# A fused attention, MLP and low-rank kernel: A tables gathered in the layout that TensorE contracts, instead of gathered by rank and transposed

## The chip, the cores and the metric

One core of one Trainium2 chip. The metric is the device time of one execution in microseconds, the median of the runs. [...]

## The reference

x has 32 sequences of 32 tokens of 512 channels. Four blocks follow one another, each adds to x: paged attention with 32 query and 8 key heads, a gated MLP with a low-rank addition per sequence, a low-rank layer per sequence, and a dense layer with a low-rank addition per sequence. The last three, cut to what matters:

```python
# MLP: F = 1376, RANK = 16, SCALE = 0.5; per sequence b the tables A[i[b]], B[i[b]]
def lora_add(base, inp, A, B):
    t = jnp.einsum('bri,bni->bnr', A[0][lora_indices], inp)
    return base + jnp.einsum('bor,bnr->bno', B[0][lora_indices], t) * SCALE
gate = lora_add(jnp.einsum('bnh,fh->bnf', x, W_gate), x, A_gate, B_gate)
up = lora_add(jnp.einsum('bnh,fh->bnf', x, W_up), x, A_up, B_up)
act = jax.nn.silu(gate) * up
x = x + lora_add(jnp.einsum('bnf,hf->bnh', act, W_down), act, A_down, B_down)
# second: rank 16, tables chosen by adapter_ids
x = x + jnp.einsum('bnr,bor->bno', jnp.einsum('bni,bri->bnr', x, B[adapter_ids]), A[adapter_ids])
# third: rank 32, lora_A of shape (5, 512, 32) chosen by labeler_index
low = jnp.einsum('bsi,bir->bsr', x, lora_A[labeler_index])
x = x + jnp.einsum('bsi,oi->bso', x, W) + jnp.einsum('bsr,or->bso', low, lora_B_w) * 0.5
```

## The kernel before

Four stages stand one behind the other, each a block of five instruction streams (one an engine) that starts when all engines have left the block ahead: the projections (`project_qkv`), attention (`attend`), the output projection (`project_out`), and the last three layers (`tail`). x is kept in SBUF with the channels on the partitions, in four chunks of 128, for all 1024 tokens.

`tail` runs twice, for 512 tokens (16 sequences) each, `body(0, True)` and then a loop of one turn. In each half: the first low-rank product of x with the A tables of gate and up; eleven gates (`gate(h, first, f)`, one for each 128 of the padded 1408 hidden columns), each with 24 products of x with the gate and up weights (every fp32 operand is split into an upper part and a rest, by ScalarE and VectorE, and multiplied as three products, `product3`), then the low-rank B tables (L1315); after each gate but the first the low-rank product of the hidden columns one gate back (`t_down`, L1326); the down product over eleven chunks of 128 rows, whose weights SP loads into two buffers (`load_down`, L1203), ScalarE copies (L1439) and VectorE subtracts (L1504); the second layer (L1372, L1379); the third (L1387, products with its weights, L1403).

The tables per sequence are picked from HBM by indirect DMAs that POOL issues (`gather`, L1114). For eight sequences (or four, with rank 32) one gather brings 128 rows, sequence by rank on the partitions, with the channels along the row. That is the layout that the B tables need. The A tables are contracted over channels, so they need the channels on the partitions: TensorE transposes each chunk of 128x128 by the identity into PSUM (`transposes`, L1281), four chunks in a step, and ScalarE copies a step out (`copy_out`, L1422) into `gu_t`, `dn_t`, `b2_t` or `a3_t`. The list `TR` has 16 steps a half: four for gate and up, six for down, two for the second layer, four for the third. The first six (`FIRST_TR`) stand at the opening of the half, ahead of everything else on TensorE and ScalarE; the other ten one behind each gate:

```python
for k in range(FIRST_TR):
    transposes(h, first, k)
...
for f in range(FCH):
    gate(h, first, f)
    if FIRST_TR + f < TR_N:
        transposes(h, first, FIRST_TR + f)
    if f >= 1:
        t_down(h, first, f - 1)
```

The gathers go into four `rows` buffers; for the first half they are issued during `project_out`. `b2` and `a3` come into the same buffers as soon as the transposes have read them (`tail_tr`), and the gathers for the second half at the end of the first, then the B tables `b_gu`. SP's order in a half is written out by hand: gate weights `w_gu` (512 KB, L1098) as the lower parts of an earlier load are done, then the down weights.

## Time and profile before

| | us |
|---|---|
| median of 3 runs | 1506.84 |
| lowest, highest | 1504.74, 1507.27 |
| the profiled execution, its own time | 1513.58 |
| its span, first to last instruction | 1511.7 |
| TensorE busy in the span | 1448.6 |
| VectorE busy | 1026.9 |
| ScalarE busy | 910.1 |
| POOL busy | 723.2 |

Times in the rows are microseconds from the start of the span of that one profiled execution. `tail` starts at about 1177 us, its second half at 1344. A row of the chain of waits tells what the last instruction depended on; a row of the timeline gives the idle time of the engine before an instruction and what ended it. PEclk is TensorE's granted clock as a share of its full 2.4 GHz; a DMA share of 1.00 means that all 16 engines were busy.

### The profile page before, as it was taken

To read this page: it belongs to the slowest core of one execution; us is meant where nothing else is said; L and a number is where in the kernel's file an instruction comes from. 1 tells how busy PE (TensorE), PEld (TensorE's weight loads), DVE (VectorE), ACT (ScalarE), POOL (GpSimd) and SP (SyncE) were. 2 spreads that over 40 slices of the span, in tenths; PEclk is the share of its full clock that TensorE was granted. 3 is DMA by queue.
4 is the path that set the end of the run, shared out by engine and by line. 5 is a ranking of instruction groups with operands and counts; after the bars stand their busy time and mean duration, and the time that the engine had idled before them with its cause. 6 is when DMAs were issued, how large, how long until landed. Compare 5 with 4: busy or idle time off the path is not lost. (4 is left out here: it accounts for less than half of the span.)

```text
span 1511.7 us, 31471 instructions
## 1 busy us (share of the span) xinstructions
PE 1448.6 (96%) x9132; PEld 1294.0 (86%) x9132; DVE 1026.9 (68%) x2333; ACT 910.1 (60%) x2158; POOL 723.2 (48%) x1009
## 2 busy tenths in 40 slices
PE   5999999989999999999999999989999999999998
PEld 4778888879999999999999999978888788778886
DVE  8989999538999999889998898853322332243223
ACT  5878888647888888788877787743320332123221
POOL 7556565556777877777777777510000022000100
PEclk9999999999999999999999999999999999999999
DMA  5224243487888888988888888765220433432211
GB/s 162 85 84 166 85 154 124 144 303 247 271 274 281 274 277 289 295 260 274 276 265 266 274 284 257 289 248 217 117 83 0 168 112 117 137 105 73 95 56 49
DMA packets 191454, 284.80 MB, mean 188 GB/s; under 512 B 15650, under 2 KB 151074, under 8 KB 185379
## 3 DMA queue, kind: packets, MB, share of 16 engines
q1 hardware_dynamic: 163490, 184.15, 37.5%
q0 software_dynamic: 27904, 99.90, 19.3%
q8 instruction: 33, 0.54, 0.2%
q14 instruction: 27, 0.21, 0.0%
HBM read 239.95 MB, written 44.04 MB: 188 GB/s over the span
## 5 line engine op out<-in xcount | busy, mean ns | idle before, releaser
L841 PE MATMUL ps<-probs_t,v_pages 128*128 128x128 f32 x2048 | 274.5, 278 | 9.3 <-ACT probs_new_t L878 7.2
L841 PEld LDWEIGHTS ps<-probs_t,v_pages 128*128 128x128 f32 x2048 | 251.7, 194 | 14.2 <-ACT probs_new_t L878 8.3
L892 ACT ACTIVATE probs<-probs,low 128x544 f32<-128x544 f32 x256 | 192.0, 750 | 111.3 <-DVE low L936 110.3
L929 DVE TENSOR_TENSOR k_lo<-k_pages,k_hi 128x576 fp32r<-128x576 f32 x256 | 198.2, 775 | 49.2 <-ACT k_hi L869 49.2
L114 PE MATMUL ps<-k_hi,q_lo 128*128 128x272 f32 x512 | 172.0, 336 | 15.6 <-DVE k_lo L929 8.0
L936 DVE CUSTOM_DVE_ANT_0 probs<-ps,mask 128x544 f32<-128x544 f32 x256 | 182.7, 714 | 0.0
L869 ACT ACTIVATE k_hi<-k_pages 128x576 fp32r<-128x576 f32 x256 | 170.6, 668 | 12.9 <-DMA k_pages<-in_k_pages 12.1
L923 DVE TENSOR_SCALAR probs<-probs,inv 128x544 f32<-128x544 f32 x256 | 149.3, 583 | 38.3 <-PE ps L116 4.6
L114 PE MATMUL ps<-w_qkv_hi,x_lo 128*128 128x512 f32 x384 | 159.6, 416 | 11.6 <-POOL w_qkv_lo L597 10.3
L215 POOL DMA_INDIRECT v_pages<-in_v_rows,v_rows_now x128 | 131.1, 1024 | 58.5 <-issue 30.4
L202 POOL DMA_INDIRECT k_pages<-in_k_pages,k_rows_now x128 | 131.0, 1024 | 55.1 <-issue 29.3
L877 ACT ACTIVATE probs_t<-ps 128x512 f32<-128x512 f32 x256 | 147.8, 577 | 14.2 <-PE ps L829 14.1
L826 PE MATMUL ps<-consts,probs 128*128 128x128 f32 x1024 | 155.2, 275 | 0.0
L613 POOL TENSOR_TENSOR turned<-m 128x512 f32<-128x512 f32 x80 | 103.1, 1289 | 102.7 <-ACT normed L453 67.0
L116 PE MATMUL ps<-w_qkv_lo,x_hi 128*128 128x512 f32 x384 | 151.6, 395 | 0.0
L115 PE MATMUL ps<-w_qkv_hi,x_hi 128*128 128x512 f32 x384 | 151.0, 393 | 0.0
L116 PE MATMUL ps<-k_lo,q_hi 128*128 128x272 f32 x512 | 150.3, 294 | 0.0
L115 PE MATMUL ps<-k_hi,q_hi 128*128 128x272 f32 x512 | 150.0, 293 | 0.0
L778 POOL TENSOR_TENSOR q_lo<-q,q_hi 128x128 fp32r<-128x128 f32 x256 | 136.4, 533 | 20.5
L776 POOL CAST q_hi<-q 128x128 fp32r<-128x128 f32 x256 | 112.3, 439 | 31.7 <-PE ps L116 12.4
L826 PEld LDWEIGHTS ps<-consts,probs 128*128 128x128 f32 x1024 | 123.6, 141 | 0.3 <-DVE probs L923 0.2
L114 PEld LDWEIGHTS ps<-k_hi,q_lo 128*128 128x128 f32 x512 | 98.4, 192 | 21.0 <-issue 12.2
(135 smaller groups left out, 3235.6 us busy)
## 6 DMA issues: line engine op xcount, KB each, us to landing
k_pages<-in_k_pages SPq DMA_DIRECT2D x384, 128.0 KB
q_scratch<-k_pages SPq DMA_DIRECT2D x8, 2048.0 KB, 7.3
q<-q_scratch SPq DMA_DIRECT2D x32, 512.0 KB
o_scratch<-o_t SPq DMA_DIRECT2D x32, 512.0 KB
o_in<-o_scratch SPq DMA_DIRECT2D x16, 1024.0 KB, 8.8
w_qkv<-in_w_qkv SPq DMA_DIRECT2D x11, 1024.0 KB, 8.9
w_gu<-in_w_gu SPq DMA_DIRECT2D x22, 512.0 KB, 4.0
k_pages<-k_scratch SPq DMA_DIRECT2D x64, 128.0 KB
```

Source lines behind the costliest of these rows:

```text
L114: nc.tensor.matmul(dst, ll, rh, start=start, stop=False)
L115: nc.tensor.matmul(dst, lh, rh, start=False, stop=False)
L116: return nc.tensor.matmul(dst, lh, rl, start=False, stop=stop)
L778: nc.gpsimd.tensor_tensor(q_lo[slot][:, :], q[n][:, h, :], q_hi[slot][:, :], ALU.subtract)\
L826: nc.tensor.transpose(ps[:, (4 + b) * BANK + c * P:(4 + b) * BANK + c * P + P], src[:, CHUNK[c]:CHUNK[c] + P], ident)
L841: nc.tensor.matmul(dst, vg[n][:, c, h * D:h * D + D], pt[b][:, c, :], start=(c == 0), stop=False)
L869: nc.scalar.activation(k_hi[j % RING][:, :, :], kg[n][:, :, h, :], ACT.Copy).then_inc(k_hi_done, 1)
L877: nc.scalar.activation(pt[b][:, :, :].rearrange("p c x -> p (c x)"), bank(ps, 4 + b), ACT.Copy)
L892: nc.scalar.activation(p[:, :], p[:, :], ACT.Exp, bias=low[b][:, 0:1], scale=-1.0, accum_out=tot[b][:, :]).then_inc(exp_done, 1)
L923: nc.vector.tensor_scalar(p[:, :], p[:, :], inv[j % 2][:, 0:1], None, ALU.mult).then_inc(prob_done, 1)
L929: nc.vector.tensor_tensor(k_lo[j % RING][:, :, :], kg[n][:, :, h, :], k_hi[j % RING][:, :, :], ALU.subtract)\
L936: nc.vector.tensor_tensor_reduce(out=pr[j % PROBS][:, :].rearrange("p (g x) -> p g x", g=2), in0=score_banks(j), in1=mask[j // HK][:, :].r ...
```

## The change

The A tables are laid out in HBM by the rows that are contracted: for each table entry 128 rows (one a partition), each with all chunks and ranks of that partition. A gather brings the tables of one sequence into a staging tile `stage[n][:, b, :]`; there are 16 sequences a half, so 16 gathers for a table of a half. ScalarE copies from the staging tile into the same `gu_t`, `dn_t`, `b2_t`, `a3_t` as before (`arrange`). The transposes, their PSUM steps and the `rows` buffers are gone. The 16 steps (`ARRANGE`) have the third layer ahead of the second; the first four of the first half stand at the end of `project_out`, those of the second half ahead of the splits of x, the two next ones behind the first two weight splits. `a_gu` and `a3` share one staging tile, `a_down` and `b2` the other, so POOL waits on `arranged` before it gathers into one again. The index table is worked out for each sequence and partition (`ia`), and the integer input grows from 312 to 400 columns.

```diff
-GATHERS = ([("a_gu", 2 * HID, g) for g in range(GPH)] + [("a_down", FPAD, g) for g in range(GPH)]
-           + [("b2", HID, GPH + g) for g in range(GPH)] + [("a3", HID, 2 * GPH + g) for g in range(GPH3)])
...
+A_TABLES = {"a_gu": (2 * CH, RANK), "a_down": (FCH, RANK), "b2": (CH, RANK), "a3": (CH, R3)}
+SEQ_H = BATCH // 2
+STAGE_W = [2 * CH * RANK, FCH * RANK]
...
-                    nc.vector.tensor_scalar(t["i3"][:, :], ints[:, I_L3:I_END], float(R3), col(C_R32), ALU.mult, ALU.add)
+                    nc.vector.tensor_scalar(t["ia"][:, :], ints[:, I_A1:I_END], float(P), col(C_PART), ALU.mult, ALU.add)
...
                 gather_index(nc, pool, t, tf, 0)
-                for n in range(2 * GPH):
-                    gather_rows(nc, pool, a, tf, n)
+                gather_table(nc, pool, a, tf, "a_gu")
+                gather_table(nc, pool, a, tf, "a_down")
...
                 with act.Fori(1, HK // 2) as it:
                     body(it, False)
+                for k in range(GU_STEPS):
+                    arrange(nc, act, tf, 0, k)
...
+STEP_CH = 4
+ARRANGE = ([("a_gu", g, c) for g in range(GPH) for c in range(0, 2 * CH, STEP_CH)]
+           + [("a_down", g, c) for c in range(0, FCH, STEP_CH) for g in range(GPH)]
+           + [("a3", g, 0) for g in range(GPH3)] + [("b2", g, 0) for g in range(GPH)])
+GU_STEPS = 2 * CH // STEP_CH * GPH
+STAGE = {"a_gu": (0, 1), "a_down": (1, 1), "a3": (0, 2), "b2": (1, 2)}
...
-        "rows": [sb(f"rows{n}", [P, width]) for n, width in enumerate(ROW_WIDTHS)],
...
+        "stage": [sb(f"stage{n}", [P, SEQ_H, width]) for n, width in enumerate(STAGE_W)],
...
-def gather_rows(nc, pool, a, tf, n):
-
-    table, width, col = GATHERS[n]
-    gather(nc, pool, a, tf, tf["rows"][ROW_BUF[n]][:, 0:width], table, col, tf["rows_in"][ROW_BUF[n]])
+def gather_table(nc, pool, a, tf, table):
+
+    chunks, rank = A_TABLES[table]
+    n = STAGE[table][0]
+    at = 2 * GPH + {"a_gu": 0, "a_down": 0, "b2": 1, "a3": 2}[table] * SEQ_H
+    for b in range(SEQ_H):
+        gather(nc, pool, a, tf, tf["stage"][n][:, b, 0:chunks * rank], table, at + b, tf["stage_in"][n])
+
+
+def arrange(nc, act, tf, h, k, dn_t=None, b2_t=None):
+
+    table, g, c = ARRANGE[k]
+    chunks, rank = A_TABLES[table]
+    n, use = STAGE[table]
+    size = min(STEP_CH, chunks - c)
+    dst = {"a_gu": tf["gu_t"], "a_down": dn_t, "a3": tf["a3_t"], "b2": b2_t}[table][g]
+    seqs = P // rank
+    if g == 0 and c == 0:
+        act.wait_ge(tf["stage_in"][n], (h * 2 + use) * SEQ_H * 16)
+    nc.scalar.activation(
+        dst[:, c:c + size, :].rearrange("p c (b r) -> p c b r", r=rank),
+        tf["stage"][n][:, g * seqs:(g + 1) * seqs, c * rank:(c + size) * rank].rearrange("p b (c r) -> p c b r", r=rank),
+        ACT.Copy).then_inc(tf["arranged"], 1)
...
-                        pool.wait_ge(tr_done, h * TR_N)
-                        for n in range(2 * GPH):
-                            gather_rows(nc, pool, a, tf, n)
+                        pool.wait_ge(arranged, h * AR_N)
+                        gather_table(nc, pool, a, tf, "a_gu")
+                        gather_table(nc, pool, a, tf, "a_down")
...
-                    for n in range(2 * GPH, len(GATHERS)):
-
-                        before = max(m for m in range(n) if ROW_BUF[m] == ROW_BUF[n])
-                        pool.wait_ge(tr_done, h * TR_N + done_after([before], FCH))
-                        gather_rows(nc, pool, a, tf, n)
+                    pool.wait_ge(arranged, h * AR_N + GU_STEPS)
+                    gather_table(nc, pool, a, tf, "a3")
+                    pool.wait_ge(arranged, h * AR_N + done_after("a_down", FCH))
+                    gather_table(nc, pool, a, tf, "b2")
...
                 def body(h, first):
-                    for k in range(FIRST_TR):
-                        transposes(h, first, k)
                     for g in range(GPH):
                         dst = t_bank(h, first, T_GU + g)
-                        pe.wait_ge(tr_out, h * TR_N + done_after([g], 2 * CH))
+                        pe.wait_ge(arranged, h * AR_N + done_after("a_gu", 2 * CH, g))
...
                         gate(h, first, f)
-                        if FIRST_TR + f < TR_N:
-                            transposes(h, first, FIRST_TR + f)
...
                 def body(h, first):
-                    for k in range(FIRST_TR):
-                        copy_out(h, first, k)
                     if not first:
 
+                        act.wait_ge(t_mm, h * T_MM)
                         act.wait_ge(gate_mm, h * FCH)
+                    for k in range(GU_STEPS if first else 0, GU_STEPS):
+                        place(h, k)
                     for c in range(CH):
                         nc.scalar.activation(x_hi[:, c, :], t["x"][:, c, bass.ds(h * HALF, HALF)], ACT.Copy)\
                           .then_inc(x_hi_done, 1)
                     for f in range(2):
                         split_gate(h, first, f)
+                    for k in range(GU_STEPS, FIRST_AR):
+                        place(h, k)
...
+    def by_row(w):
+
+        n, rank, width = w.shape
+        return w.reshape(n, rank, width // P, P).transpose(0, 3, 2, 1).reshape(n * P, -1)
...
-        "b2": c(x["L2_cond_B"].reshape(-1, HID)),
+        "b2": c(by_row(x["L2_cond_B"])),
```

TensorE at the opening of the second half, before, from the last products of the first (`ps` is PSUM, `consts` holds the identity, `t` and `b` are the third layer's B side, `x_t` is x). The waits in brackets are semaphores; steps that read alike are left out.

```order
L1403 MATMUL ps<-t,b 128x512 x3
L1408 UNCONDITIONAL_BRANCH
L1281 MATMUL ps<-consts,rows 128x128 [waits tail_tr_out,rows_in0]
L1281 MATMUL ps<-consts,rows 128x128 x3
L1281 MATMUL ps<-consts,rows 128x128 [waits tail_tr_out]
L1281 MATMUL ps<-consts,rows 128x128 [waits tail_tr_out,rows_in1]
L1281 MATMUL ps<-consts,rows 128x128 [waits tail_tr_out,rows_in2]
L1281 MATMUL ps<-consts,rows 128x128 [waits tail_tr_out,rows_in3]
L1338 MATMUL ps<-x_t,gu_t 128x256 [waits tail_tr_out,t_done]
L1338 MATMUL ps<-x_t,gu_t 128x256 x7
```

The same place in the changed kernel (L1351 is L1338 of before).

```order
L1414 MATMUL ps<-t,b 128x512 x3
L1419 UNCONDITIONAL_BRANCH
L1351 MATMUL ps<-x_t,gu_t 128x256 [waits arranged,t_done]
L1351 MATMUL ps<-x_t,gu_t 128x256 x7
L116 MATMUL ps<-x_half_hi,w_gu_lo 128x512 [waits xh_lo,acc_added,w_gu_lo]
```

The six transpose steps are gone; the product of x with the A tables now waits for ScalarE's copies (`arranged`).

POOL in the loop of the second half, before (the tables are named by their HBM tensors: `in_a_gu`, `in_a_down`, `in_b_gu`, `in_b` for b2, `in_a` for a3).

```order
L1114 DMA rows<-in_a_gu,tail_rows_now 128x1024 [waits tail_idx,tail_tr]
L1114 DMA rows<-in_a_gu,tail_rows_now 128x1024
L1114 DMA rows<-in_a_down,tail_rows_now 128x1408 x2
L1114 DMA b_gu<-in_b_gu,tail_rows_now 128x2816 [waits gate_mm]
L1114 DMA rows<-in_b,tail_rows_now 128x512 [waits tail_tr] x2
L1114 DMA rows<-in_a,tail_rows_now 128x512 [waits tail_tr] x4
L1114 DMA b_dn<-in_b_down,tail_rows_now 128x512 [waits acc_mm]
```

The same place in the changed kernel.

```order
L1133 DMA stage<-in_a_gu,tail_rows_now 128x128 [waits tail_idx,arranged]
L1133 DMA stage<-in_a_gu,tail_rows_now 128x128 x15
L1133 DMA stage<-in_a_down,tail_rows_now 128x176 x16
L1133 DMA b_gu<-in_b_gu,tail_rows_now 128x2816 [waits gate_mm]
L1133 DMA stage<-in_a,tail_rows_now 128x128 [waits arranged]
L1133 DMA stage<-in_a,tail_rows_now 128x128 x15
L1133 DMA stage<-in_b,tail_rows_now 128x64 [waits arranged]
L1133 DMA stage<-in_b,tail_rows_now 128x64 x15
L1133 DMA b_dn<-in_b_down,tail_rows_now 128x512 [waits acc_mm]
```

Four gathers ahead of the second half's B tables became 32, and the third layer's gathers moved ahead of the second's.

## Rows read from the trace of the kernel before

**Rows 1.** The page, part 1: busy us, share of span, instructions by engine.
```profile
PE 1448.6 (96%) x9132; PEld 1294.0 (86%) x9132; DVE 1026.9 (68%) x2333; ACT 910.1 (60%) x2158; POOL 723.2 (48%) x1009
```

**Rows 2.** Windows, first half's gates: us, busy by engine, PEclk, DMA share, GB/s.
```profile
1195.00:1282.00 87.00, 86.45 (x406) 72.62 (x405) 26.00 (x33) 26.73 (x43) 15.00 (x17) 1.00 0.33 97
```

**Rows 3.** The chain that ended last, openings of both halves and gates: start, us.
```profile
1176.80 2.96 PE ps L1281 x12
...
1181.74 6.91 PE ps L1338 x32
...
1203.51 0.44 PE ps L1281 x4
...
1212.02 0.33 PE ps L1281 x3
...
1279.88 0.60 ACT gated L1458
...
1344.04 0.45 PE ps L1281 x4
...
1347.78 6.91 PE ps L1338 x32
```

**Rows 4.** Timeline of PE at the first opening: start, us, instruction, [idle before <-releaser].
```profile
1176.80 3.53 PE L1281 MATMUL ps<-consts,rows 128*128 128x128 f32 x16 [2.84 <-PEq L990]
```

**Rows 5.** Window of the first opening; columns as in Rows 2.
```profile
1177.00:1180.00 3.00, 3.00 (x15) 2.63 (x15) 0.00 (x0) 1.40 (x3) 1.89 (x3) 0.51 0.74 229
```

**Rows 6.** The chain that ended last, down stage of the first half.
```profile
1286.61 6.46 DMA w_dn<-in_w_down
1293.10 0.64 ACT w_dn_hi L1439
...
1294.51 0.50 PE ps L114
```

**Rows 7.** Timeline of PE, then of ACT, down stage of the first half.
```profile
1294.51 0.50 PE L114 MATMUL ps<-hidden_hi,w_dn_lo 128*128 128x512 f32 x1 [1.21 <-DVE w_dn_lo L1504]
...
1300.34 0.63 ACT L1439 ACTIVATE w_dn_hi<-w_dn 128x512 fp32r<-128x512 f32 x1 [2.09 <-PE ps L116]
```

**Rows 8.** Windows in the down stages of the first and of the second half.
```profile
1283.00:1287.00 4.00, 4.00 (x19) 3.31 (x18) 0.98 (x2) 0.63 (x1) 0.00 (x0) 1.00 1.04 424
...
1456.00:1460.00 4.00, 4.00 (x19) 3.34 (x18) 0.69 (x1) 1.23 (x2) 0.00 (x0) 1.00 0.43 116
```

**Rows 9.** Timeline of DVE at the second opening.
```profile
1344.08 0.69 DVE L1518 TENSOR_TENSOR x_t<-x_t,ps 128x512 f32<-128x512 f32 x1 [0.17 <-PE ps L1403]
...
1348.96 2.50 DVE L1511 TENSOR_TENSOR x_half_lo<-x_t,x_half_hi 128x512 fp32r<-128x512 f32 x4 [4.19 <-ACT x_half_hi L1448]
...
1351.46 2.36 DVE L1498 TENSOR_TENSOR w_gu_lo<-w_gu,w_gu_hi 128x1024 fp32r<-128x1024 f32 x2
```

**Rows 10.** Groups by line and form, tail: busy us, mean ns | idle before.
```profile
L1464 ACT ACTIVATE hidden_hi<-gated 128x512 fp32r<-128x512 f32 x22 | 13.9, 633 | 2.0 <-DVE gated L1530 2.0
...
L1422 ACT ACTIVATE gu_t<-ps 128x512 f32<-128x512 f32 x16 | 9.3, 593 | 50.7 <-PE ps L1281 50.7
```

**Rows 11.** Timeline of POOL in the tail.
```profile
1178.74 0.94 POOL L1114 DMA_INDIRECT b_gu<-in_b_gu,tail_rows_now  x1 [0.30 <-issue]
...
1272.57 0.97 POOL L1114 DMA_INDIRECT rows<-in_a_gu,tail_rows_now  x1 [22.69 <-PE ps L1281]
1273.84 1.05 POOL L1114 DMA_INDIRECT rows<-in_a_gu,tail_rows_now  x1 [0.30 <-issue]
```

**Rows 12.** The page, part 5: gathers of 128 rows in the attention stage.
```profile
L202 POOL DMA_INDIRECT k_pages<-in_k_pages,k_rows_now x128 | 131.0, 1024 | 55.1 <-issue 29.3
```

**Rows 13.** DMA issues, 1179.5 to 1182 us: KB each, median us to landing.
```profile
b_gu<-in_b_gu,tail_rows_now POOLq DMA_INDIRECT x1, 11.2
```

**Rows 14.** DMA queues, 400 to 960 us: packets, MB, share of 16 engines.
```profile
q1 hardware_dynamic: 113868, 83.29, 49.5%
```

**Rows 15.** Gathers into tile rows: us to landing.
```profile
DMA to landing us min/median/max: 3.2/4.3/13.5
```

More of the change, by code:

```diff
@@ L1105, in gather_index @@
     nc.gpsimd.tensor_copy(idx[:, GPH:2 * GPH], t["i2"][:, bass.ds(h * GPH, GPH)])
-    nc.gpsimd.tensor_copy(idx[:, 2 * GPH:], t["i3"][:, bass.ds(h * GPH3, GPH3)]).then_inc(tf["idx_done"], 1)
+    for n in range(3):
+        at = 2 * GPH + n * SEQ_H
+        last = nc.gpsimd.tensor_copy(idx[:, at:at + SEQ_H], t["ia"][:, bass.ds(h * SEQ_H + n * BATCH, SEQ_H)])
+    last.then_inc(tf["idx_done"], 1)
     pool.wait_ge(tf["idx_done"], h + 1)
@@ L1131, in tail @@
         DN_N = FCH + CH
-        rows, w_gu = tf["rows"], tf["w"]
+        w_gu = tf["w"]
         w_hi = [sb(f"w_gu_hi{n}", [P, 2, CH, P], F32R) for n in range(2)]
@@ L1169, in tail @@
         ident = t["c"][:, C_ID:C_ID + P]
[L1173 to L1183 removed]
+        AR_N = len(ARRANGE)
+        done_after = lambda table, c=0, g=GPH3: max(k for k, (m, g0, c0) in enumerate(ARRANGE) if m == table and c0 <= c and g0 <= g) + 1
+        FIRST_AR = done_after("a_down", 0)
+        LATER_AR = {k - FIRST_AR + (k >= done_after("a_down", FCH)): k for k in range(FIRST_AR, AR_N)}
+        assert max(LATER_AR) < FCH
         T_GU, T_DN, T_2, T_3, T_N = 0, GPH, 2 * GPH, 3 * GPH, 3 * GPH + 1
@@ L1238, in body @@
                     if not first:
-                        for n in range(len(rows)):
-                            pool.wait_ge(rows_in[n], h * ROW_BUF.count(n) * 16)
+                        for n in range(2):
+                            pool.wait_ge(stage_in[n], h * 2 * SEQ_H * 16)
                         pool.wait_ge(b_gu_in, h * GPH * 16)
@@ L1271, in _ @@
             def _(pe):
-                def transposes(h, first, k):
-                    n, c0, chunks = TR[k]
-                    if c0 == 0:
-                        buf = ROW_BUF[n]
-                        pe.wait_ge(rows_in[buf], (h * ROW_BUF.count(buf) + ROW_BUF[:n].count(buf) + 1) * 16)
-                    if not first or k >= 2:
-                        pe.wait_ge(tr_out, h * TR_N + k - 1)
-                    for c in range(chunks):
-                        last = nc.tensor.transpose(ps[:, k % 2 * BANK + c * P:k % 2 * BANK + c * P + P],
-                                                   rows[ROW_BUF[n]][:, (c0 + c) * P:(c0 + c) * P + P], ident)
-                    last.then_inc(tr_done, 1)
                 def t_bank(h, first, k):
@@ L1412, in _, with place @@
             def _(act):
-                def copy_out(h, first, k):
-                    n, c0, chunks = TR[k]
-                    act.wait_ge(tr_done, h * TR_N + k + 1)
-                    if k == 0 and not first:
-                        act.wait_ge(acc_mm, h * A_N)
-                    if n == A3[0]:
+                def place(h, k):
+                    if ARRANGE[k][0] == "a3":
                         act.wait_ge(t_mm, h * T_MM + T_GU + GPH)
-                    nc.scalar.activation(TR_TO[n][:, c0:c0 + chunks, :].rearrange("p c x -> p (c x)"),
-                                         bank(ps, k % 2, chunks * P), ACT.Copy).then_inc(tr_out, 1)
+                    arrange(nc, act, tf, h, k, dn_t, b2_t)
                 def split_gate(h, first, f):
@@ L1460, in body @@
                             split_gate(h, first, f + 2)
-                        if FIRST_TR + f < TR_N:
-                            copy_out(h, first, FIRST_TR + f)
+                        if f in LATER_AR:
+                            place(h, LATER_AR[f])
                         act.wait_ge(hid_done, h * FCH + f + 1)
@@ L1592, in laid_out @@
     ints[:, I_L2:I_L3] = i32(x["itok_B_4_50"]).reshape(-1, GRP).T[part // RANK]
-    ints[:, I_L3:I_END] = i32(x["itok_B_0_2"]).reshape(-1, GRP3).T[part // R3]
+    for at, name in ((I_A1, "itok_B_2_6"), (I_A2, "itok_B_4_50"), (I_A3, "itok_B_0_2")):
+        ints[:, at:at + BATCH] = i32(x[name])[None, :]
     consts = np.zeros((P, C_END), np.float32)
```

45 lines of the change are left out of this document (18 added, 27 removed).

## The prediction

> **What bounds the kernel now.** I read the page's busy shares first, then the windows of the last stage, then the chain of waits with its idle times. TensorE is busy 96% of the span [rows 1], and in the gates of the last stage's first half 86.45 of 87.00 us, while VectorE and ScalarE work 26.00 and 26.73 us there and the DMA engines a third of the time [rows 2]. The chain of waits goes through TensorE alone there. So any matmul taken from TensorE in this stage shortens the run, as long as what feeds it still comes in time. The transposes of the A tables are such matmuls. They stand on the chain at three kinds of place: at the opening of the first half from 1176.80 to 1181.74, at the opening of the second from 1344.04 to 1347.78, and behind ten gates of each half as a piece of 0.44 us (four chunks) or 0.33 us (three) [rows 3]. The reader should also see three waits near them. TensorE sits idle 2.84 us at the block border before the first opening [rows 4], and its granted clock over the next 3 us is 0.51, that is the lower level, 1.2 GHz [rows 5]. In the first half's down product one weight load takes 6.46 us to land [rows 6], and TensorE idles 1.21 us for it [rows 7], at a time when the DMA engines move 424 GB/s; the same stage of the second half needs 116 [rows 8].
>
> **The change part by part.**
>
> *Transposes behind the gates.* Each half loses ten pieces: eight of 0.44 and two of 0.33 us [rows 3], 3.52 + 0.66 = 4.18 us. Nothing else ends there: TensorE's idle time in the whole stretch is 0.55 us [rows 2]. Two halves: **8.36 us**, all on the path.
>
> *Second opening.* 24 transposes and two waits for ScalarE's copies go. The product of x with the A tables starts at 1344.04 where it started at 1347.78: **3.74 us** [rows 3]. What is late next is VectorE: before, it ends its additions to x at 1344.08 + 0.69 = 1344.77, then waits 4.19 us for the upper parts of x, which stood behind the copies in ScalarE's queue [rows 9]. Now ScalarE has those parts done during the last products, so VectorE goes on at 1344.77. From there four lower parts of x and the first of two lower parts of the weights take 2.50 + 1.18 = 3.7 us, to 1348.5; the product of 6.91 us would end at 1344.04 + 6.91 = 1350.95. The gate finds its operands 2.5 us ahead. All four times move together, so I take the 3.74 in full.
>
> *First opening.* The four copies for the first tables move into the output stage, where ScalarE has nothing left to do (50.7 us of idle time stand before these copies now, most of it there [rows 10]). So 1181.74 - 1176.80 = 4.94 us go [rows 3]. But the lower clock does not go. It follows the idle time at the block border, which stays. Over 3.0 us at 0.51, and 0.2 before them, 1.6 us of full-speed work are lost [rows 5]; before, the transposes and their waits bore that, now the product does. Gain: 4.94 - 1.6 = 3.3 us. The ends are 4.9 (the clock is up) and 1.7 (it stays down for as long again). I take 3.3, as the rows show it.
> Then the gates' B tables may be late. Their second gather is issued at 1178.74 [rows 11] and lands 11.2 us later [rows 13], at 1189.9. They are wanted after the first gate's 24 products. Twelve products take 0.63 + 2.09 = 2.72 us [rows 7], so 24 take 5.44, and the moment is 1176.80 + 6.91 + 1.6 + 5.44 = 1190.8. The margin is 0.9 us, but the third gate's weight load, which follows the lower parts of the first, comes forward into this burst; its 0.5 MB at 424 GB/s [rows 8] are 1.2 us. I charge 0.3 us (ends 0 and 2). Together: **3.0 us**.
>
> *ScalarE.* 32 copies from PSUM at 593 ns become 32 from SBUF that read 16 or 32 elements at a time; the nearest row is 633 ns for as many elements from SBUF [rows 10]. Ends: 0.59, and three times that if the short runs cost. Even 1.8 us for ten copies adds 12 us to 26.73 in 87 us of gates [rows 2]. Cover: TensorE's own work; price of the copies on the path: nothing.
>
> *POOL and DMA.* In place of 10 gathers a half there are 64 of 128 rows in four groups of 16 (512, 704, 512 and 256 bytes a row), beside the six for the B tables that stay. Gathers follow each other 1273.84 - 1272.57 = 1.27 us apart [rows 11]; in the attention stage 128-row gathers of 1 KB rows take 1024 ns on POOL [rows 12], so the price is of the rows' number, which is the same. The first 32 come in the output stage and have most of it. In a half, the group for b2 waits for the copy in gate 3 (counted from 0) and is wanted at gate 9, six gates of 8.51 - 0.44 = 8.07 us later [rows 3]: 16 x 1.27 = 20.3 us and a landing of 13.5 at the most [rows 15] fit into 48. Behind it in POOL's queue stand the gathers for the down product's B tables, wanted later still. For the second half, POOL now waits for the last copy of the first (gate 10's activation at 1279.88 less 7.2 saved by then, plus two ScalarE steps: 1273.9). Then 32 gathers and two for the gates' B tables: the last is issued at 1273.9 + 33 x 1.27 = 1315.8 and lands 11.2 us on, at 1327.0. It is wanted at 1347.78 + 6.91 + 5.44 - 12.1 = 1348.0. Slack: 21 us. So the gathers cost nothing on the path as long as one takes less than (1348.0 - 11.2 - 1273.9) / 33 = 1.9 us.
> The Trainium skill ("DMA: Bandwidth & Descriptors", sections "Rules for kernel authors" and "Anatomy of one DMA — SWDGE (gpsimd) path") speaks against this: small transfers should be coalesced, under 64 KB one pays mostly overhead, and a DMA of this path costs about 2.0 us plus its bytes at 436 GB/s. By that rule, if they went end to end, a gather of 64 KB would be an estimated 2.15 us, the second half would wait 33 x 0.24 = 8 us, and the run would be near 1498. The trace speaks against it here: gathers issued 1.27 us apart [rows 11] land 3.2 us or more after their issue [rows 15], so they overlap.
>
> *The down product of the first half.* Before, the large gathers for the second half, B tables among them, fall into this stage as one burst [rows 8]. Now the small ones trickle through it and the B tables come after it, at about 1314, when the down product is over. A packet of 0.73 KB costs 0.495 x 560 us x 16 / 113868 = 39 ns of one engine [rows 14], so 128 packets on 16 engines 0.31 us in each 1.27: a quarter of the DMA, beside 0.43 that the stage needs [rows 8]. That leaves room, so I expect the 1.21 us of idle time [rows 7] to go: **1.2 us** (ends 0 and 1.2; worse is a rival).
>
> *Elsewhere.* A longer integer table at the start (45 KB, at 424 GB/s 0.1 us) and a wider index computation on VectorE: under 0.2 us, no gain.
>
> **Sum.** 8.36 + 3.74 + 3.0 + 1.2 = 16.3 us. The profiled execution took 1513.58 us (span 1511.7), so it would take 1497.3. It stands 6.7 us above the median of the three runs, 1506.84; the stages are the same, so I take the 16.3 from the median: **1490.5 us**.
>
> **The rivals.**
> (a) *The trickle slows the down product's weight loads.* Two buffers take turns; a load that lands L us after its issue, plus 1.41 us of split (1293.10 to 1294.51 [rows 6]), has to fit into two products of 2.72. The limit is L = 4.03. The burst gave 6.46 once. At 5.25, midway, each of nine later chunks loses (5.25 + 1.41 - 5.44) / 2 = 0.6 us: 5.5 us, and the 1.2 is not gained: 1497.2 us. At 6.46 for all it is 10.9 us: 1502.6. Against it: the DMA share worked out above, 0.7.
> (b) *The change doesn't do what it says at the gates:* with the pieces gone TensorE waits for something else as long. 16.3 - 8.36 = 7.9 us are left: 1498.9. Against it: all others are busy a third of the time [rows 2].
> (c) *Slower: the gathers do not overlap.* If the next is served only when the last has landed, each takes at least 3.2 us [rows 15]. The B tables of the second half then land at 1273.9 + 33 x 3.2 + 11.2 = 1390.7, 42.7 us after they are wanted; net 26.4 us slower: 1533.2. It decides from 1.9 us a gather, and from 2.4 the whole gain is lost. For it: so many gathers in a row stand nowhere in this trace. Against it: [rows 11, 12].
>
> **How the numbers follow.** What I forecast: 0.76; its own range is 1487.5 (clock up, a low median) to 1495.1 (lower clock for longer, 2 us for the B tables, no 1.2). (a) 0.10, (b) 0.05, (c) 0.06; 0.03 for a loss that eats the gain by chance. A measurement of this kernel can tell about 0.2%, 3 us, from no change. Faster: 0.76 + 0.10 + 0.05 = 0.91; same 0.03; slower 0.06. The range goes from 1487 to 1498, which takes in the midway case of (a).
>
> **What would show it.** Right: the product of x with the A tables first on TensorE after both openings; gates 8.07 us apart where they were 8.51; the granted clock still near 0.5 for 3 us at the first opening, and little or no wait for the B tables there; no wait for a weight load in the first down product; POOL's gathers 1.27 us apart and over by about 1317. Wrong: a wait of TensorE for the tables' copies or B tables at the second opening, weight loads that land after more than 4 us, or gates still 8.5 us apart.

## The result, and the profile after the change

The changed kernel takes 1494.65 us (median of five runs, 1488.52 to 1498.96) against 1506.84 us of the kernel before (five runs, 1504.65 to 1509.50): ratio 0.9909, 95% interval 0.9884 to 0.9933, that is 10 to 17.5 us less. The ratios here and below are not those of the two medians (0.9919 here), but the medians' ratio lies in each interval. The forecast was 1490.5 us and 16.3 us of gain. The profiled execution took 1495.53 us, span 1493.7.

TensorE's busy time, page part 1 (to [rows 1]; TensorE is PE in the rows, its weight loads PEld, VectorE DVE, ScalarE ACT, GpSimd POOL and SyncE SP):

```profile
PE 1433.2 (96%) x9008; PEld 1278.4 (86%) x9008; DVE 1028.2 (69%) x2333; ACT 911.2 (61%) x2158; POOL 835.0 (56%) x1121
```

124 matmuls are gone and TensorE is busy 15.4 us less, while POOL is busy 112 us more. The chain of waits in the gates of the first half (to [rows 3]; start, us):

```profile
1204.86 1.73 PE ps L1330 x8
1206.59 0.86 PE ps L1341 x4
...
1212.94 1.73 PE ps L1330 x8
```

The product with the B tables (L1330) is followed at once by that of the gated values (L1341); the 0.44 us between them is gone and gates are 8.08 us apart. TensorE still has next to no idle time there, and VectorE and ScalarE are as lightly loaded as in [rows 2]. This is the window of the gates from the second one on (us, busy by engine, PEclk, DMA share, GB/s):

```profile
1191.70:1274.00 82.30, 81.76 (x365) 68.36 (x364) 26.65 (x34) 26.70 (x43) 28.91 (x32) 1.00 0.23 76
```

The first opening, timeline of TensorE (to [rows 4]; start, length, line, what ended the idle time before):

```profile
1174.51 8.66 PE L1351 MATMUL ps<-x_t,gu_t 128*128 128x256 f32 x32 [2.84 <-PEq L992]
...
1189.30 1.99 PE L1330 MATMUL ps<-t_gu,b_gu 128*128 128x256 f32 x8 [0.65 <-DMA b_gu<-in_b_gu,tail_rows_now]
```

then that of POOL (to [rows 11]):

```profile
1175.21 1.45 POOL L1133 DMA_INDIRECT b_gu<-in_b_gu,tail_rows_now  x1 [140.02 <-POOLq L992]
1176.96 0.94 POOL L1133 DMA_INDIRECT b_gu<-in_b_gu,tail_rows_now  x1 [0.30 <-issue]
```

and its windows (to [rows 5]):

```profile
1174.00:1177.00 3.00, 2.49 (x6) 2.08 (x7) 2.04 (x5) 2.51 (x5) 1.48 (x2) 0.53 0.47 146
1177.00:1180.00 3.00, 3.00 (x14) 2.56 (x14) 3.00 (x5) 2.98 (x5) 2.40 (x2) 0.90 0.92 318
```

The product of x with the A tables is the first thing on TensorE. The idle 2.84 us and the lower clock behind them (0.53 in the first window, near the lower level of 1.2 GHz) stayed, so it takes 8.66 us where it took 7.07 in the kernel before; and the gates' B tables come 0.65 us late. Their second gather is issued 2.45 us behind the opening, 0.5 us later than before (1178.74 - 1176.80 = 1.94), as the first takes 1.45 us on POOL in place of 0.94. The second opening, timelines of TensorE and VectorE (to [rows 3, 9]):

```profile
1330.31 3.59 PE L1414 MATMUL ps<-t,b 128*128 128x512 f32 x8
1333.74 7.07 PE L1351 MATMUL ps<-x_t,gu_t 128*128 128x256 f32 x32
...
1346.10 1.89 PE L1330 MATMUL ps<-t_gu,b_gu 128*128 128x256 f32 x8
```

```profile
1334.54 2.53 DVE L1519 TENSOR_TENSOR x_half_lo<-x_t,x_half_hi 128x512 fp32r<-128x512 f32 x4
1336.99 2.35 DVE L1506 TENSOR_TENSOR w_gu_lo<-w_gu,w_gu_hi 128x1024 fp32r<-128x1024 f32 x2
```

Nothing stands between the last product (L1414) and the next (L1351), and no idle time is noted on any row. VectorE's 4.19 us wait of [rows 9] is gone; the first half of its w_gu_lo pair ends at about 1338.2, and the product at 1340.5.

The down product of the first half, timeline of TensorE, and two windows in it (to [rows 7, 8]):

```profile
1272.64 1.13 PE L1341 MATMUL ps<-gated,dn_t 128*128 128x256 f32 x4 [0.54 <-DVE gated L1538]
...
1303.57 3.61 PE L1372 MATMUL ps<-t_dn,b_dn 128*128 128x256 f32 x16
```

```profile
1279.00:1283.00 4.00, 4.00 (x20) 3.30 (x19) 0.96 (x2) 1.26 (x2) 2.98 (x4) 1.00 0.58 178
1283.00:1287.00 4.00, 4.00 (x19) 3.33 (x18) 1.12 (x2) 0.63 (x1) 3.16 (x3) 1.00 0.39 116
```

No row between the two shows idle time, and the DMA engines move 116 to 178 GB/s where the burst of [rows 8] moved 424. What replaced the burst, timeline of POOL (to [rows 11]):

```profile
1273.19 0.96 POOL L1133 DMA_INDIRECT stage<-in_a_gu,tail_rows_now  x1 [22.32 <-ACT b_t L1156]
1274.46 0.94 POOL L1133 DMA_INDIRECT stage<-in_a_gu,tail_rows_now  x1 [0.30 <-issue]
...
1315.89 1.19 POOL L1133 DMA_INDIRECT b_gu<-in_b_gu,tail_rows_now  x1 [0.30 <-issue]
```

33 steps in 42.7 us, 1.29 us each. The copies on ScalarE cost about the same from SBUF in short runs as they did from PSUM, 619 against 593 ns ([rows 10]; group of instructions: busy us, mean ns):

```profile
L1156 ACT ACTIVATE gu_t<-stage 128x512 f32<-128x512 f32 x16 | 9.3, 619 | 0.0
```

### The profile page after: what moved, and what is told of

Its sections match the earlier page's. It is cut to its first block and busy times, and to the rows that moved or that the text cites. A ratio compares the mean times of both kernels' runs of the same rounds, so it can differ in the third digit from the quotient of the medians.

```text
span 1493.7 us, 31423 instructions
## 1 busy us (share of the span) xinstructions
PE 1433.2 (96%) x9008; PEld 1278.4 (86%) x9008; DVE 1028.2 (69%) x2333; ACT 911.2 (61%) x2158; POOL 835.0 (56%) x1121
## 5 line engine op out<-in xcount | busy, mean ns | idle before, releaser
L871 ACT ACTIVATE k_hi<-k_pages 128x576 fp32r<-128x576 f32 x256 | 170.6, 668 | 12.0 <-DMA k_pages<-in_k_pages 11.2
```

Of the source, the lines that this page charges most:

```text
L871: nc.scalar.activation(k_hi[j % RING][:, :, :], kg[n][:, :, h, :], ACT.Copy).then_inc(k_hi_done, 1)
```

## The experiments

Each kernel is the changed one with one edit. The times of e1 to e4 come from one chip and one set of runs of the kernel before (1507.7 us), those of e5 to e7 from another (1506.7), those of e8 and e9 from a third (1510.74).

**e1 and e2: both kernels once more.** No edit. Expected of e1:

> The kernel before once more, unedited, as the profile and the times that the others of this call are held against. Its profile: gates 8.51 us apart, both openings as in the rows ahead of the prediction, ratio 1.000 within the spread of its runs (about 0.2%). If its profiled time comes out near its median and not 6.7 us above it, the 18 us between the first two profiles held some 2 us from ahead of the tail that are no effect of the change.

and of e2:

> The changed kernel once more, unedited. By the sum of the prediction (16.3 us, all of it in the tail) the ratio is 0.989 and the tail of its profile, from the first matmul of the opening to the end, is 15 to 17 us shorter than that of the kernel before in this call. If part of the gain is lost again, as the first pair of medians (12.2 us) leaves room for, the ratio is 0.992 and some stretch ahead of the tail is longer than in the kernel before by the 4 us that are missing.

Measured: e1 1508.19 us, ratio 1.0005 (0.9985 to 1.0024), profiled span 1502.5; e2 1492.22 us, ratio 0.9916 (0.9886 to 0.9945), span 1490.3. The timelines of TensorE, first of e1, then of e2:

```profile
1168.06 4.31 PE L1281 MATMUL ps<-consts,rows 128*128 128x128 f32 x20 [2.84 <-PEq L990]
...
1172.99 7.07 PE L1338 MATMUL ps<-x_t,gu_t 128*128 128x256 f32 x32
...
1185.38 1.89 PE L1315 MATMUL ps<-t_gu,b_gu 128*128 128x256 f32 x8
```

```profile
1172.04 8.70 PE L1351 MATMUL ps<-x_t,gu_t 128*128 128x256 f32 x32 [2.84 <-PEq L992]
...
1186.07 1.89 PE L1330 MATMUL ps<-t_gu,b_gu 128*128 128x256 f32 x8
```

The tail can be cut at starts that both kernels have: the opening, the first product with the gates' B tables, the last product of the gates' down tables, the product with the down B tables, the last group of products of the half (L1403, L1414 after), the second half's first product with the gates' B tables, and the end of the span. The second opening is counted from that last group. In us, from the timelines:

| stretch | before, two profiles | after, two profiles | gain | forecast |
|---|---|---|---|---|
| first opening to first B product | 17.18, 17.32 | 14.79, 14.03 | 2.4 and 3.3 | 3.0 |
| to the gates' last product, first half | 87.28, 87.27 | 83.34, 83.20 | 3.9 and 4.1 | 4.2 |
| to the product with the down B tables | 32.42, 31.82 | 30.93, 30.90 | 1.5 and 0.9 | 1.2 |
| to the last product of the half | 26.77, 26.72 | 26.74, 26.74 | 0.0 | 0 |
| last group to the second half's first B product | 19.56, 19.56 | 15.79, 15.79 | 3.8 | 3.7 |
| to the end of the span | 151.7, 151.8 | 147.6, 147.6 | 4.1 | 4.2 |
| the tail | 334.9, 334.4 | 319.2, 318.3 | 15.7 and 16.2 | 16.3 |

So the tail repeats within 1 us, and the gain in it is 15.7 to 16.2 us. What does not repeat lies ahead of it: the tail starts at 1176.80 and 1168.06 us in the two profiles of the kernel before, at 1174.51 and 1172.04 in those after. So of the 18 us between the first two spans 2.3 are no effect of the change in the tail. Part of it can be seen in windows of the earlier stages, which the change leaves as they were. First e1, then e2:

```profile
80.00:90.00 10.00, 7.37 (x37) 5.76 (x36) 9.32 (x20) 7.96 (x23) 7.15 (x6) 1.00 0.01 2
640.00:650.00 10.00, 9.41 (x81) 9.39 (x82) 7.56 (x20) 6.94 (x17) 7.74 (x15) 1.00 0.64 188
```

```profile
80.00:90.00 10.00, 7.32 (x28) 5.58 (x27) 8.55 (x18) 5.34 (x15) 6.36 (x5) 0.83 0.01 2
640.00:650.00 10.00, 7.86 (x53) 7.80 (x54) 5.87 (x17) 5.40 (x13) 6.72 (x15) 0.83 0.62 188
```

In the same stretch the granted clock is 1.00 in one profile and 0.83 in the other, with far fewer matmuls in the 10 us. In the first pair it is the other way round: 0.83 in both windows before the change, 1.00 in both after it. The clock does not account for all of it, as that profile with 1.00 reaches the tail at 1174.51, later than e2 with 0.83. The expectation's second reading (ratio 0.992, and a stretch ahead of the tail longer after the change) fits e2's ratio and this pair (1168.06 against 1172.04), and is reversed in the first pair. Over all nine profiles with the changed tail, the experiments' included, it starts between 1167.31 and 1174.51, within the 1168.06 to 1176.80 of the kernel before but for 0.8 us. That speaks for scatter between executions, not for an effect of the change; what makes up the scatter stays open.

**e3: dead transposes back on TensorE.**

```diff
+                def idle_transposes(k):
+                    for c in range(min(4, TR_CHUNKS[k])):
+                        nc.tensor.transpose(ps[:, k % 2 * BANK + c * P:k % 2 * BANK + c * P + P], ident, ident)
+
+                TR_CHUNKS = [4] * 8 + [3] * 2 + [4] * 6
...
+                    for k in range(6):
+                        idle_transposes(k)
...
+                        if 6 + f < 16:
+                            idle_transposes(6 + f)
```

The first loop stands at each opening, the second behind gate f.

> The changed kernel with the 124 transposes put back on TensorE at their old places, of the identity into a bank that nobody reads, with no new wait; the tables still come through the staging tile and ScalarE. Theory of the sum (TensorE sets the gates and both openings): 8.36 us come back at the gates (8.07 us apart become 8.5), and 24 x 0.108 = 2.6 us at each opening, 13.5 us in all, so the ratio rises from 0.989 to 0.998. Rival b of the prediction (something else sets the gates, and what is gained comes from the waits alone): gates 8.08 us apart as in the changed kernel, ratio within 0.2% of the changed kernel's. If only the gates answer and not the openings, it is 8.4 us and 0.9945.

Measured: 1507.78 us, ratio 1.0011 (0.9989 to 1.0032); the profiled tail is 331.5 us. By the times the whole gain is gone, somewhat more than the 0.998 expected. By the profiled tail 3 us of it are left (334.9 and 334.4 before): the waits for copies at the openings and the wait in the down product, which this kernel does not bring back. Timeline of TensorE at the first opening, then the chain of waits between two gates:

```profile
1170.04 4.25 PE L1302 MATMUL ps<-consts 128*128 128x128 f32 x24 [2.84 <-PEq L992]
1174.12 7.07 PE L1359 MATMUL ps<-x_t,gu_t 128*128 128x256 f32 x32
...
1186.48 1.89 PE L1336 MATMUL ps<-t_gu,b_gu 128*128 128x256 f32 x8
```

```profile
1219.54 1.73 PE ps L1336 x8
1221.27 0.44 PE ps L1302 x4
...
1228.06 1.73 PE ps L1336 x8
```

Gates are 8.52 us apart again, and the stretch of the first half's gates is 87.28 us, to the hundredth that of the kernel before. The openings are 16.44 and 18.45 us: 1.7 to 2.4 and 2.7 us more than in the changed kernel. In the profile the tail is 12.3 to 13.2 us longer than in the changed kernel, where 13.5 were expected; the ratios of e2 and e3 lie 0.0095 apart, 14.3 us. Rival (b) falls: it is TensorE that sets the gates. The first row also shows what [rows 5] could only suggest. At this border whatever comes first after the idle time pays for the low clock: here 24 transposes that take 4.1 us where the same 24 take 2.6 us at the second opening, and the product behind them is back at 7.07.

**e4: twice as many gathers.**

```diff
+    half = chunks // 2 * rank
     for b in range(SEQ_H):
-        gather(nc, pool, a, tf, tf["stage"][n][:, b, 0:chunks * rank], table, at + b, tf["stage_in"][n])
+        for lo, hi in ((0, half), (half, chunks * rank)):
+            pool.sem_inc(tf["gather_go"], 1)
+            nc.gpsimd.indirect_dma_start(tf["stage"][n][:, b, lo:hi], None, a[table],
+                                         bass.IndirectOffsetOnAxis(ap=tf["idx"][:, at + b:at + b + 1], axis=0),
+                                         element_offset=lo).then_inc(tf["stage_in"][n], 16)
...
```

The counts that ScalarE and POOL wait for are doubled with it.

> The changed kernel with every gather of a table cut in two (the same bytes, 64 instead of 32 gathers ahead of each b_gu pair, ScalarE's copies as they are). Theory (POOL's gathers are free as long as the last b_gu is issued a landing ahead of the second half's first gate): at 1.25 us apart the last b_gu goes out at about 1273.2 + 65 x 1.25 = 1354.5 us, and by the 11.2 us of its landing the first gate of the second half waits about 19 us beyond 1346.3 us; ratio 0.989 + 0.013 = 1.002. Rival (a gather's price goes by its bytes, so that halves cost half): the last issue stays near 1316 us and nothing changes, ratio 0.989.

Measured: 1512.1 us, ratio 1.0031 (1.0007 to 1.0056), 4 us slower than the kernel before and 20 slower than the changed one. Timelines of POOL, then of TensorE:

```profile
1266.16 0.96 POOL L1146 DMA_INDIRECT stage<-in_a_gu,tail_rows_now  x1 [0.97 <-ACT b_t L1161]
...
1347.25 0.94 POOL L1146 DMA_INDIRECT stage<-in_a_down,tail_rows_now  x1 [0.30 <-issue]
...
1349.74 0.95 POOL L1133 DMA_INDIRECT b_gu<-in_b_gu,tail_rows_now  x1 [0.30 <-issue]
```

```profile
1358.38 3.75 PE L1335 MATMUL ps<-t_gu,b_gu 128*128 128x256 f32 x8 [19.18 <-DMA b_gu<-in_b_gu,tail_rows_now]
```

The rival falls: a gather costs POOL 1.25 to 1.3 us whether it brings 512 bytes a row or half of that. The wait is the 19 us expected, in part by luck: the last issue came 83.6 us behind the first where 65 x 1.25 = 81.3 were expected, and its tables landed 8.6 us later in place of 11.2. The clock behind the wait is low: this one product takes 3.75 us in place of 1.89. So the cover of the gathers is finite: 32 more of them, some 41 us on POOL, use up the slack of 21 us and leave 19 of waiting, which is more than the whole gain.

**e5: TensorE kept busy at the border.**

```diff
                 body(HK // 2 - 1, False, True)
+                pe.wait_ge(added, CH)
+                for _ in range(WARM):
+                    nc.tensor.matmul(bank(ps, 0), w_hi[1][:, 0, 0:P], o_hi[1][:, 0, seqs(0), :], start=True, stop=True)
```

WARM is 12.

> The changed kernel with 12 more matmuls of 0.23 us at the end of the output stage, into a bank whose sums are already added and that nobody reads, so that TensorE has work in the 2.84 us that it idles while VectorE ends the last four additions. Theory of the sum (the low clock behind this idle time costs the first product 1.6 us): the granted clock stays up, the product takes 7.07 in place of 8.70 us, and the first gate's products with the B tables come up to 1.6 us sooner; but the B tables, issued no sooner, land only 0.9 us ahead of use in the repeated run of the changed kernel and 0.65 us late in its first profile, so a wait of 0.7 to 2.3 us for them shows in its place and the gain is 0 to 0.9 us. Rival (the lower clock comes with the stage border and not with the idle time): the product still takes 8.7 us and nothing changes. If the extra matmuls delay the border, the product starts more than 2.84 us after the last one of the output stage.

Measured: 1490.91 us, ratio 0.9884 (0.9830 to 0.9937), not to be told from that of the changed kernel. Timeline of TensorE and the window of the product's first 3 us:

```profile
1170.33 7.14 PE L1355 MATMUL ps<-x_t,gu_t 128*128 128x256 f32 x32 [0.30 <-PEq L993]
...
1185.48 2.47 PE L1334 MATMUL ps<-t_gu,b_gu 128*128 128x256 f32 x8 [2.54 <-DMA b_gu<-in_b_gu,tail_rows_now]
```

```profile
1170.00:1173.00 3.00, 2.70 (x14) 2.40 (x14) 2.03 (x4) 2.69 (x5) 1.67 (x2) 1.00 0.56 173
```

The clock theory holds: with 0.30 us of idle time in place of 2.84 the granted clock is 1.00, and the product takes 7.14 us. The 1.6 us are then lost to the wait for the gates' B tables, 2.54 us, somewhat over the 2.3 expected at most. The opening is 15.15 us long where the changed kernel has 14.03 and 14.79, so nothing is won.

**e6: the burst back in the down product.**

```diff
-                        pool.wait_ge(arranged, h * AR_N)
-                        gather_table(nc, pool, a, tf, "a_gu")
-                        gather_table(nc, pool, a, tf, "a_down")
-
                         pool.wait_ge(gate_mm, h * FCH)
                     for g in range(GPH):
                         gather(nc, pool, a, tf, b_gu[g][:, :], "b_gu", g, b_gu_in)
+                    if not first:
+
+                        pool.wait_ge(arranged, h * AR_N)
+                        gather_table(nc, pool, a, tf, "a_gu")
+                        gather_table(nc, pool, a, tf, "a_down")
```

> The changed kernel with the two large B gathers for the second half issued ahead of the 32 small ones instead of behind them, so that they fall into the first half's down product as before the change. Theory of the 1.2 us term (the burst of the B gathers, not the small gathers, makes a weight load late there): TensorE waits 0.6 to 1.2 us again for a split of the down weights in this stage, the stretch from the last gate's down product to the product with the down B tables is 31.8 to 32.4 us in place of 30.9, and the time rises by 0.9 to 1.5 us; nothing else moves, as all tables land well ahead of the second half. Rival (the wait went for another reason, such as gates that end sooner): still 30.9 us and no wait.

Measured: 1493.35 us, ratio 0.9901 (0.9872 to 0.9931). The edit is too small for the medians; the timeline of TensorE shows it:

```profile
1268.99 1.13 PE L1342 MATMUL ps<-gated,dn_t 128*128 128x256 f32 x4 [0.55 <-DVE gated L1539]
...
1281.59 0.50 PE L116 MATMUL ps<-hidden_hi,w_dn_lo 128*128 128x512 f32 x1 [0.58 <-DVE w_dn_lo L1513]
...
1300.77 3.61 PE L1373 MATMUL ps<-t_dn,b_dn 128*128 128x256 f32 x16
```

The wait for the split of a down weight is back, 0.58 us, and the stretch is 31.78 us. It was 31.82 with the same 0.58 us of wait in e1, and 30.9 in all profiles where the B tables come last (but e7, whose clock is low there). So the gain of this term comes from the order of the gathers. At the first opening, which this edit leaves as it was, the gates' B tables come 1.08 us late here, and the opening is 15.16 us long.

**e7: gathers that do not overlap.**

```diff
...
         gather(nc, pool, a, tf, tf["stage"][n][:, b, 0:chunks * rank], table, at + b, tf["stage_in"][n])
+        pool.wait_ge(tf["stage_in"][n], (h * 2 + use - 1) * SEQ_H * 16 + b * 16 + 16)
...
```

`gather_table` is handed the half `h`, and `use` is the table's place in its staging tile.

> The changed kernel with POOL waiting after every gather of a table until it has landed, so that none overlaps. Theory (the time of a lone gather is its latency, and only the overlap of several in flight makes 32 of them fit): one every 3.0 to 3.2 us. The B tables of the second half land at about 1270 + 32 x 3.1 + 1.25 + 11.2 = 1382 us where they are wanted at 1342.7, TensorE waits 38 to 41 us there, and the clock is down for a while behind that wait: 1531 to 1536 us, ratio 1.017. By the estimate of 2.15 us a gather (the Trainium skill, DMA: Bandwidth & Descriptors) a wait of 8 to 10 us: about 1502, ratio 0.997. In the first half the gathers for b2 (16 x 3.1 = 50 us from 1217) come close to their use at 1264, so 0 to 4 us more may show there.

Measured: 1611.98 us, ratio 1.0709 (1.0650 to 1.0767). The price of one was near and the total far off. Timeline of POOL for the second half's tables, then of TensorE:

```profile
1303.17 1.48 POOL L1133 DMA_INDIRECT stage<-in_a_gu,tail_rows_now  x1 [0.85 <-POOL tail_rows_now L1124]
...
1310.80 0.94 POOL L1133 DMA_INDIRECT stage<-in_a_gu,tail_rows_now  x1 [2.24 <-DMA stage<-in_a_gu,tail_rows_now]
1314.08 1.46 POOL L1133 DMA_INDIRECT stage<-in_a_gu,tail_rows_now  x1 [2.35 <-DMA stage<-in_a_gu,tail_rows_now]
...
1418.76 0.94 POOL L1133 DMA_INDIRECT b_gu<-in_b_gu,tail_rows_now  x1 [2.40 <-DMA stage<-in_a_down,tail_rows_now]
```

```profile
1295.66 2.07 PE L1342 MATMUL ps<-gated,dn_t 128*128 128x256 f32 x4 [25.29 <-DVE gated L1539]
...
1428.82 3.78 PE L1331 MATMUL ps<-t_gu,b_gu 128*128 128x256 f32 x8 [51.44 <-DMA b_gu<-in_b_gu,tail_rows_now]
```

Most lone gathers take 0.94 us on POOL and 2.2 to 2.4 us more until they have landed, some 3.2 us, but some take longer, and the average over these 32 is 3.6. What the expectation left out is POOL's queue in the first half: the 16 gathers for A3, at 4.3 us on average (the first, in the burst of the opening, 11.5), and behind them the 16 for b2 run without a break from 1172 to 1294 us. ScalarE waits 31 us for b2 with the gates' activations behind it in its queue, TensorE 25.29 us through VectorE, and the second half's gathers start 33 us later than in e2. The same happens in the second half. TensorE's waits of this kind add up to 108 us (25.29 + 51.44 + 28.4 in two waits + 3.3) of the 120 that this kernel takes longer than the changed one.
The Trainium skill ("DMA: Bandwidth & Descriptors", section "Anatomy of one DMA — SWDGE (gpsimd) path") gives 2.0 us and the bytes at 436 GB/s, an estimated 2.15 us for 64 KB. Here a lone gather of 128 rows took 3.2 us, 2.25 of them behind POOL's own part, so the estimate is near for that part and too low for the whole; and gathers in flight together came 1.25 us apart, so the sum of such prices is too high for many. The same page's rule to coalesce small transfers (section "Rules for kernel authors") fits e7, where each is waited for, and not the changed kernel.

**e8 and e9: A3 later, without and with the busy border.**

```diff
+                    pool.wait_ge(gate_mm, h * FCH + 1)
                     pool.wait_ge(arranged, h * AR_N + GU_STEPS)
                     gather_table(nc, pool, a, tf, "a3")
```

> The changed kernel with the 16 gathers for the A3 table, which follow the gates' B tables in POOL's queue at the first opening, held until the first gate's products are done. Theory (the first opening is now bound by the DMA engines, which move some 400 GB/s for 12 us from the border on: the gates' B tables, the third and fourth gate's weights, and about eight of these small gathers, 8 x 64 KB or 1.2 us of it): the second B table lands 10.5 to 11.5 us after its issue in place of 10.7 to 12.7, and TensorE waits 0 to 0.3 us for it; the time is the changed kernel's less 0.6 us at most, within what can be measured. The b2 gathers behind them end later (some 20 us of them from the first gate on) but before their use. Rival (the small gathers do not matter, the landing varies by itself): landings of 10.7 to 12.7 us as in the runs so far.

> Both edits: the 12 more matmuls at the border and the late A3 gathers. Theory: the product starts at full clock (7.07 to 7.14 us) and the second B table, landing 10.5 to 11.5 us after an issue 2.4 us behind the border, makes TensorE wait 0.6 to 1.4 us instead of the 2.54 us of the warm border alone; opening to the first product with the B tables 13.2 to 14.0 us where the changed kernel has 14.0 to 15.0; 0.5 to 1 us below the changed kernel, ratio 0.990 +- 0.002. Rival: wait of 2 us or more, 15 us, no gain over the changed kernel.

Measured: e8 1493.09 us, ratio 0.9871 (0.9842 to 0.9899); e9 1491.8 us, ratio 0.9874 (0.9847 to 0.9901). Timelines of TensorE, e8 and then e9:

```profile
1172.18 8.63 PE L1352 MATMUL ps<-x_t,gu_t 128*128 128x256 f32 x32 [2.84 <-PEq L992]
...
1186.18 1.99 PE L1331 MATMUL ps<-t_gu,b_gu 128*128 128x256 f32 x8
```

```profile
1170.95 7.14 PE L1356 MATMUL ps<-x_t,gu_t 128*128 128x256 f32 x32 [0.30 <-PEq L993]
...
1184.25 1.99 PE L1335 MATMUL ps<-t_gu,b_gu 128*128 128x256 f32 x8 [0.69 <-DMA b_gu<-in_b_gu,tail_rows_now]
```

The opening is 14.00 us in e8 and 13.30 in e9, the shortest of all kernels, and the wait with a busy border falls from 2.54 to 0.69 us. The second B table landed 11.5 us after its issue in e8 and 10.8 in e9; without the edit it was 12.3, 10.7, 11.0, 12.7 and 12.7 us in the changed kernel's two profiles, e3, e5 and e6. So late small gathers may help, but with 10.7 and 11.0 inside the spread one profile each does not settle it, and the rival stands. The theory's 400 GB/s for 12 us was too high as well: in the changed kernel's two profiles it is 331 and 346 GB/s over these 12 us, and 395 and 414 in the last six. From the last product of the output stage, which starts 3.22 us ahead of the opening in the changed kernel and 3.40 in e9, to the first B product it is 16.7 us in e9, 17.3 and 18.0 in the changed kernel. So e9 gains 0.5 to 1.3 us there against the changed kernel, which the times can't tell from nothing. Its ratio lies 0.0006 below the range expected, whose 0.990 +- 0.002 the interval overlaps.

## Why the prediction was right, and where its sizes were off

*Gates, 8.36 us.* Measured 8.0 to 8.2: 3.9 and 4.1 in the first half, 4.1 in the stretch that holds the second half's. e3 puts the work back and gets the old pitch back. Shown.

*Second opening, 3.74 us.* Measured 3.77 in both pairs. The operands of the gate, forecast 2.5 us ahead of use, were 2.3 us ahead.

*First opening, 3.0 us.* Measured 2.4 and 3.3. The lower clock moved from the transposes to the product as the prediction said (8.66 us, 1.6 more than 7.07), and e3 and e5 show both sides of it. The charge of 0.3 us for the gates' B tables was one figure for something that varies: 0.65 us in the first profile, none in e2, 1.08 in e6. Two things moved: the second gather is issued 0.5 us later behind the opening than the forecast took, and it lands 10.7 to 12.7 us after that where 11.2 was taken. Where they come late, the time of the first B product is set by them and not by the clock: e5 takes the clock's part away and the wait grows to 2.54 us. So the bound from 4.9 us (the clock is up) was out of reach with the B tables where they are; with A3 held back as well, e9's opening is 13.30 us, 4.0 less than in e1 (3.8 counted from the last product of the output stage).

*Down product, 1.2 us.* Measured 1.5 and 0.9. The wait it removes was 1.21 us in one profile of the kernel before and 0.58 in the other, and a wait costs some 0.3 us more than its idle time, as products that otherwise start 0.23 us apart, each noted with 0.39 us, cannot overlap across it. So 1.2 is the middle of what was measured by chance: the forecast took the idle time of one profile and left out this rest. e6 shows the cause, the burst. The DMA share of 0.7 was too high: the two windows shown have 0.58 and 0.39, and the stage from 1274 to 1302 us has 0.45.

*POOL and ScalarE at nothing.* Right: 1.29 us a gather where 1.27 was forecast, the copies 619 ns. That the last issue came at 1315.9 (forecast 1315.8) is chance: the tail began 2.3 us earlier in that profile, and counted from its start the issue came 2.4 us later than forecast. The slack was 19.1 and 20.8 us in the two profiles, with landings of 11.1 and 9.4 us, where 21 were forecast. e4 shows that the cover ends about there.

*The rivals.* (a) Weight loads in the first down product land 2.6 to 3.0 us after issue, under the limit of 4.03. (b) fell with e3. (c) needed gathers that do not overlap; they do. Its price, at least 3.2 us a gather, was about met in e7 (3.6 on average over the second half's 32), but its time, 1533 us, was too short by 79 us: the prediction followed only the 33 gathers for the second half and not the 32 of the first half that stand ahead of them in POOL's queue. That was the weakest step of the working, and it had no part in the forecast. The estimate of 1498 by the Trainium skill ("DMA: Bandwidth & Descriptors", section "Anatomy of one DMA — SWDGE (gpsimd) path") lies above the measured interval (1489.4 to 1496.7) by little; what speaks against it is that TensorE does not wait for the tables at the second opening.

*The median.* The forecast took the 16.3 us from the median of three runs. The medians give 12.2 us in the first comparison, and in the second 15.5 against the kernel before (16.0 against e1); both intervals contain 16.3, and the profiled tails give 15.7 and 16.2. In the profiles all that differs by more than 1 us between two executions of one kernel lies ahead of the tail. That the 4 us by which the first median missed the forecast come from there too is likely, but not shown, as only one of the executions behind each median has a trace.

## What to carry to other kernels

When one engine is busy all through a stage and all others a third of the time, as here, work moved off it can come back as time one to one, and its price can be read from the chain of waits; what has to be worked out is the slack of whatever feeds the new place. Count that slack in the issuing engine's queue from its first entry to its last, with every group that stands ahead: 34 gathers with some 20 us to spare cost nothing, 32 more cost 19 us of waiting, and waiting for each one cost 120. Where an idle stretch has brought TensorE's clock down, as at the border here, the first instructions behind it pay for that whatever they are, so removing them moves the cost to the next ones.

## What the runs showed of the hardware

- A gather of 128 rows costs POOL about 1.25 us (0.94 and 0.30 of issue) whether it brings 256, 320, 384, 512 or 704 bytes a row (e2, e4; single ones up to 2.2), and mostly about 3.2 us when it is waited for (e7; 3.6 on average over 32).
- The second of the gates' B gathers landed 10.7 to 12.7 us after its issue at the first opening of the changed kernel, e3, e5 and e6, where weights and small gathers are loaded beside it (the DMA engines move 318 GB/s in the window from 1177 us), 11.1 and 9.4 us after it in the changed kernel's second half, and 8.6 us in e4's second half, where TensorE stood idle.
- The same idle time does not always bring the clock down: near 640 us TensorE waits 2.58 us for VectorE in e1 and in e2, and the granted clock of that window is 1.00 in one and 0.83 in the other. In the two profiles of the kernel before the wait is 2.57 and 2.58 us, and over 640 to 644 us the clock is 0.58 in the first (near the lower level) and 1.00 in e1. The Trainium skill ("TensorE: Matmul & The Clock Gate", section "What's actually happening") says that the number of matmuls at the lower clock differs from run to run of one kernel; these profiles agree. At the border before the tail, with 2.84 us, it came down every time (0.50 to 0.52 over the next 3 us in nine profiles), and with 0.30 us of idle time (e5, e9) it did not (1.00).
- ScalarE's copies that read 16 or 32 elements at a time out of SBUF took 619 ns for 128x512, no more than contiguous copies (633 ns, [rows 10]).
